# A GNN kernel's last message-passing hop: the order of work inside its slots is changed on three engines

### What does this kernel compute?

```python
h = jnp.maximum(_layernorm(x), 0.0)
x = x + L2(h)                     # 6 steps: agg = segment_sum(x[row], col); x = x + relu(agg / deg @ Wh.T + bh)
h = jnp.maximum(_layernorm(x), 0.0)
x = x + L3(h)

def L3(x, edge_index, W1, b1, W2, b2):
    # norm = dinv[src] * dinv[dst], self loops included
    def gcn_conv(x, W, b):
        h = x @ W
        return segment_sum(norm[:, None] * h[src], dst) + b
    h = jnp.tanh(gcn_conv(x, W1, b1))
    return gcn_conv(h, W2, b2)
```

### What was edited?

In the last hop's slots, TensorE does the output product of the slot in front's first iteration and the transposes of its own first iteration ahead of the pair's transposes, and the other output product right behind those. ScalarE does the tanh of the slot in front first, and the pair's tanh ahead of the square root of its first normalization. VectorE does the first messages and the first `end_rows` ahead of the pair's sums and statistics, and the second `end_rows` and messages directly behind the first `sums`. In the hop's first slot there is nothing in front; there the second messages alone move up on VectorE, and the pair's tanh on ScalarE. The last slot has no pair, and nothing of one from the slot in front.

```diff
--- before.py
+++ after.py
@@ -1966,12 +1966,19 @@
             late = None
             for sl in slots:
                 j, its = sl.pair, sl.its
+                ended = its and its[0] > F0
+                if ended:
+                    end_prod(its[0] - F0 - 2)
+                    hop_turn(its[0])
                 if j is not None:
                     turn(j)
                 if j is not None and MIX < j <= D0:
                     x3(j - 1)
-                for i in its[:1]:
-                    hop_turn(i)
+                if ended:
+                    end_prod(its[1] - F0 - 2)
+                else:
+                    for i in its[:1]:
+                        hop_turn(i)
                 if late is not None:
                     turn2(late)
                     prod(late)
@@ -1979,9 +1986,6 @@
                     hop_prod(i)
                 if late is not None:
                     rows(late)
-                for i in its:
-                    if i >= F0 + 2:
-                        end_prod(i - F0 - 2)
                 for i in its[1:]:
                     hop_turn(i)
                 if j is not None and is_d(j):
@@ -2060,8 +2064,15 @@
                 if its and its[0] == F0:
                     pn.act_std(act, IT - 1)
                     end_norm(IT - 1)
+                last_hop = its and its[0] >= F0
+                if last_hop:
+                    for i in its:
+                        if i >= F0 + 2:
+                            end_tanh(i - F0 - 2)
                 if late is not None:
                     h(late)
+                    if last_hop:
+                        tanh(late)
                 if j is not None:
                     ln1.act_std(act, j)
                 if j is not None and MIX < j <= D0:
@@ -2070,11 +2081,8 @@
                     if LASTW < i < F0:
                         pn.act_std(act, i - LASTW - 1)
                         end_norm(i - LASTW - 1)
-                if late is not None:
+                if late is not None and not last_hop:
                     tanh(late)
-                for i in its:
-                    if i >= F0 + 2:
-                        end_tanh(i - F0 - 2)
                 if j is not None:
                     z(j + 1)
                     norm1(j)
@@ -2229,14 +2237,21 @@
                 last_hop = its and its[0] >= F0
                 if last_hop and its[0] == F0:
                     end_rstd(IT - 1)
+                if last_hop and its[0] > F0:
+                    messages(its[0])
+                    end_rows(its[0] - F0 - 2)
                 if j is not None:
                     x2(j)
                     if MIX < j <= D0:
                         stats2(j - 1)
-                if last_hop:
+                if last_hop and its[0] == F0:
                     messages(its[0])
                 for i in its[:1]:
                     sums(i)
+                if last_hop:
+                    if its[0] > F0:
+                        end_rows(its[1] - F0 - 2)
+                    messages(its[1])
                 if j is not None:
                     ln1.dve_rstd(dve, j)
                     if MIX < j <= D0:
@@ -2252,14 +2267,8 @@
                         end_scale(i)
                     if LASTW <= i < F0:
                         end_stats(i - LASTW)
-                if last_hop:
-                    if its[0] > F0:
-                        end_rows(its[0] - F0 - 2)
-                    messages(its[1])
                 if late is not None:
                     rows_out(late)
-                if last_hop and its[0] > F0:
-                    end_rows(its[1] - F0 - 2)
                 for i in its[1:]:
                     sums(i)
                 if j is not None and is_d(j):
```

### Where does the old version spend its time?

The page is one execution under the profiler, slowest core; times in us unless marked ns, Lnnn a source line. Parts: engine busy times, 40 slices in busy tenths (PEclk is TensorE's granted clock), DMA queues, the critical chain, the costliest instruction groups (busy, mean ns, idle before and its releaser), DMA issues. The chain is left out here.

```text
span 3351.6 us, 45814 instructions
## 1 busy us (share of the span) xinstructions
PE 2541.4 (76%) x11055; PEld 1547.8 (46%) x11055; DVE 2147.3 (64%) x7980; ACT 2002.6 (60%) x4381; POOL 1436.5 (43%) x1507
## 2 busy tenths in 40 slices
PE   5788777877677889999994576888888887765740
PEld 2555444565555645545552223545555554443520
DVE  6656777787986623333335545878787887875630
ACT  1789777766776645555555655666666665643410
POOL 6577665364525500000000004656556565544466
PEclk8899888999888989999996667999998998776875
DMA  4677555456656633333446655555555554424211
GB/s 98 187 207 218 143 159 149 145 165 185 191 176 179 181 114 133 137 138 135 135 135 191 213 199 170 167 152 173 161 157 170 160 165 144 123 80 121 77 57 41
DMA packets 528965, 504.90 MB, mean 151 GB/s; under 512 B 58706, under 2 KB 389955, under 8 KB 528616
## 3 DMA queue, kind: packets, MB, share of 16 engines
q1 hardware_dynamic: 477388, 415.73, 38.8%
q0 software_dynamic: 47184, 85.73, 10.3%
q10 hardware_dynamic: 4172, 0.99, 0.1%
HBM read 246.45 MB, written 260.27 MB: 151 GB/s over the span
## 5 line engine op out<-in xcount | busy, mean ns | idle before, releaser
L1835 POOL DMA_INDIRECT h_G<-step_tab,row_i x294 | 284.2, 967 | 452.7 <-DMA step_tab<-l_NR 249.5
L1835 POOL DMA_INDIRECT h_M<-step_tab,row_i x294 | 285.4, 971 | 182.4 <-PE h_P L1936 103.8
L796 PE MATMUL a_PA<-a_H,w 128*128 128x512 f32 x504 | 273.7, 673 | 92.1 <-ACT a_H L960 88.5
L1559 DVE TENSOR_SCALAR b_Y<-b_BP,col 128x512 f32<-128x512 f32 x148 | 109.9, 742 | 354.6 <-PE b_BP L1513 354.6
L208 ACT ACTIVATE l_ln_sd<-l_ln_mv,lneps 128x8 f32<-128x8 f32 (+1 forms) x136 | 41.0, 301 | 398.3 <-DVE l_ln_mv L2140 353.4
L1541 ACT ACTIVATE b_Z<-b_BQ,bn 128x512 f32<-128x512 f32 x148 | 115.0, 777 | 257.4 <-PE b_BQ L1505 257.2
L1513 PE MATMUL b_BP<-b_Z,w 128*128 128x512 f32 x592 | 266.3, 593 | 0.0
L1601 POOL TENSOR_TENSOR b_d<-b_d,neghalf 128x1 f32<-128x1 f32 x1 | 0.6, 565 | 592.6 <-DVE b_d L1592 592.6
L2176 DVE TENSOR_TENSOR_SCAN h_T<-keep,h_T,h_P 128x512 f32<-128x512 bf16 x196 | 223.2, 1139 | 22.8 <-PE h_P L1936 13.3
L270 POOL DMA_INDIRECT h_G<-msg_tab,row_i x147 | 143.1, 973 | 217.6 <-issue 113.0
L239 ACT ACTIVATE a_HI<-a_X,a_ln_nm,a_ln_rs 128x128 f32<-128x128 f32 x490 | 200.9, 484 | 23.7 <-DVE a_ln_nm L222 23.7
(11 more groups left out here) (384 smaller groups left out, 6573.6 us busy)
## 6 DMA issues: line engine op xcount, KB each, us to landing
b_HI<-hin_tab SPq DMA_DIRECT2D x148, 256.0 KB, 2.8
y_tab<-b_Y SPq DMA_DIRECT2D x148, 256.0 KB, 2.0
l_Y<-y_tab SPq DMA_DIRECT2D x148, 256.0 KB, 3.9
l_X<-x_tab SPq DMA_DIRECT2D x148, 256.0 KB
x_tab<-a_X SPq DMA_DIRECT2D x112, 256.0 KB
hin_tab<-a_HI SPq DMA_DIRECT2D x112, 256.0 KB
a_XR<-in_x SPq DMA_DIRECT2D x97, 256.0 KB, 4.3
out_rows<-l_O SPq DMA_DIRECT2D x97, 256.0 KB, 2.6
```

The source lines that it names most:

```text
L796: nc.tensor.matmul(PA[b][:, 0:nt * P], w[:, :], h[b][:, 0:nt, :].rearrange("p t d -> p (t d)"), start=True, stop=True).then_inc(done, 1)
L1559: nc.vector.tensor_scalar(Y[b][:, :], BP[b][:, :], col[:, C_B12:C_B12 + 1], None, ALU.add).then_inc(b_y, 1)
L1835: pool.indirect_dma_start(out=GR_[i % 2][b][:, k, :], out_offset=None, in_=table[:, :], in_offset=bass.IndirectOffsetOnAxis(ap=row_i[:, t ...
```

### What were the times without the change?

| | before |
|---|---|
| median of 3 runs | 3354.52 us |
| profiled execution's own time | 3353.41 us |
| its span | 3351.6 us |
| busy PE / DVE / ACT / POOL, share of the span | 76% / 64% / 60% / 43% |
| granted TensorE clock, mean | 0.866 of full speed |
| the 98 scatters at the end, busy POOL | 95.7 us (976 ns each) |

### What was predicted before the run?

The prediction took a chain across engines, not one engine, as the bound. About 4 us for each of four slots, 2 us for the first and 2 us for the sixth made 20 us more: 3374 us, range 3361 to 3386.

### Did it help?

The kernel now needs 0.76% more time.

The changed kernel took 3383.37 us, the median of 10 runs (3377.07 to 3392.16), beside 3359.15 us for the kernel before (3351.66 to 3363.37, 10 runs). The ratio is 1.0076, with a 95% interval from 1.0064 to 1.0087: slower by 24.2 us.

What follows compares the result with a forecast made beforehand.

Steps and rivals of the forecast that it cites:

- About 4 us for each of four slots: Last hop, second statistics to second statistics: each of four slots was forecast about 4 us longer than 30.8 us.
- The walk-through: One last-hop slot followed with the stretch's durations: 33 us at full clock, 36.5 us with TensorE slow, against 30.8 us.
- The slow case: Last-hop slot where TensorE runs slow after its idle time: 36.5 us, against 33 us at full clock.
- 2 us for the first slot and 2 us for the sixth: Last hop: 2 us more in the first slot, whose scaling waits for the second gather, and 2 us in the sixth.
- The rival: Late pair's chain overlaps better; the freed 7.16 us wait shortens five slots by about 3 us each: 3340 us; faster 0.08.

### Why was the prediction right, and where it was off?

The time came out inside the range that was stated, 3361 to 3386 us. The main cause of the loss is the place of the pair's work behind the output product, above all on VectorE. In the changed kernel VectorE waits 6.88 us for the output product before it can do the first `end_rows`, and the pair's sums and statistics, for which it had time in that wait, stand behind them. The pair's remaining work moves back with these: the late pair's transposes begin 22.97 us into a slot, where they began at 11.1 us before the change. With the pair's transposes put back to TensorE's front, and its sums and first statistics back ahead of the `end_rows`, the four slots from the first second statistics of the hop to the fifth took 121.5 us instead of 146.5 us, and the kernel was 3.4 us above the kernel before instead of 24.2 us. With the transposes alone put back they still took 139.7 us, and the kernel was 19.8 us above.

- **No engine's busy time limits a slot; a chain across engines does.** Right. VectorE's busy time in a slot is 19.80 us after and 20.04 us before, and the slot grew from 30.76 to 35.90 us.
- **The output product can't start before about 10.5 us into the slot, since its tanh stands behind the normalization and a table load.** Right: 10.44 us in the slot that was read closest, 10.4 to 12.2 us in the four. The load took 1.28 us in this trace, and the tanh began 1.32 us after the normalization's end (3110.65 to 3111.97 us). The Trainium skill, "ScalarE: Activation LUTs", section "What ACT_TABLE_LOAD costs", gives about 1.28 us for the load and 1.38 us more for a drain. The trace agrees with the first and shows no room for the second here; the measurement decides.
- **The pair's sums and the scan queue behind it, and the late pair's transposes start at 22 to 24 us instead of 11.1 us.** Right in the main: sums at 16.3 to 18.9 us, transposes at 23.0 to 25.6 us in the four slots. In its new order VectorE has nothing that it may take in the 6.88 us. The Trainium skill, "PSUM — Partial Sum Buffer", section "Engine vs sequencer instructions", has the queues of ScalarE, VectorE and GpSimd as strictly first in, first out; the traces agree, since with the transposes alone put back these ended at 3107.38 us, and the sums still began behind the `end_rows`, at 3119.87 us.
- **About 4 us for each of four slots.** The mechanism was right, the size was off: they cost 4.8, 5.4, 6.6 and 4.9 us, 21.75 us in all. The walk-through gave 33 us for a slot at full clock and 36.5 us with TensorE slow after its idle time, and the sum took the middle. Measured were 35.6 to 37.6 us: TensorE stands idle at two points of each slot, 7.0 to 8.3 us ahead of the output product and 3.7 to 4.1 us ahead of the late transposes, and the late pair's products took 2.65 to 3.78 us behind the second gap, against 1.98 us in each of the four slots with the pair put back, where there was no such gap. The slow case was the normal one.
- **2 us for the first slot and 2 us for the sixth.** 1.1 and 1.8 us. In the first slot VectorE does wait for the second gather ahead of the scaling, as was said (2.56 and 3.06 us in the trace).
- **The rival: the wait of 7.16 us ahead of the scaling of the sums, which the change takes away, shortens each slot by 3 us.** It didn't happen, but there is a small gain in the change that the pair's place hid: with the pair put back in front, the four slots took 3.2 us less than before, 0.8 us each. The first and the sixth slot gave back 3.4 us of it (25.46 instead of 24.11 us, 27.48 instead of 25.44 us), so the hop came out at 320.3 us against 319.9 us.

Two rivals for the cause were tried, and neither accounts for the loss by itself. With the late pair's transposes and product moved ahead of the output product, so that they don't wait for the bank, 17.5 us of the hop's 24.9 us were left; in the four slots 11.6 us of 21.75 us. ScalarE's new order alone, on the kernel before, left the four slots as they were; what it costs, 3.4 us, is in the sixth slot. Both are parts of the loop in the changed kernel all the same: VectorE stands idle there for another 6.54 us until ScalarE has the square root of the pair's first statistics, which the new order puts behind the late pair's tanh. With the pair put back this wait was 3.89 us, and with the late pair moved it was gone. What ScalarE's order is worth in the changed kernel isn't shown, as the changed kernel with ScalarE's old order wasn't run.

Open is a small remainder: in the kernels that change back or take over one part, the medians lie 2 to 4 us further above the kernel before than their hops are longer in the profile (with the pair in front 3.4 us against 0.4 us, with ScalarE's part alone 6.0 against 3.6). It may be no more than spread: each hop's difference lies within the 95% interval of its kernel's ratio, and the profiled executions reach the hop, ahead of everything that differs between the kernels, at 3031.7 to 3042.5 us.

### What carries over to other kernels?

When an instruction is moved to the head of an engine's queue, look up when its own input is ready in the slot, and what then stands behind it: everything queued behind inherits its wait. A wait that the profile shows is a place to put independent work, and work that filled such a gap shouldn't be moved behind the thing waited for. Where TensorE's clock falls behind a gap, as it did here, count the wait twice: as the gap, and as the slower products after it.

### What was not expected of the hardware?

The clock took part of the loss, and moving the pair back brought it back. In one slot of the changed kernel the part from the late pair's transposes to the next second statistics begins at the lower level of the clock (the granted clock is the sixth figure behind the length, counts in brackets aside: 0.50 and then 1.00):

```profile
3125.27:3130.90 5.63, 5.63 (x13) 3.33 (x14) 1.39 (x3) 1.92 (x4) 1.44 (x2) 0.50 0.10 26
...
3130.90:3138.20 7.30, 7.06 (x34) 3.93 (x34) 4.87 (x9) 6.72 (x13) 1.68 (x2) 1.00 0.32 97
```

These 12.93 us are 10.61 us, all at 1.00, in a slot of the kernel with the pair's transposes, sums and first statistics put back in front, with the same instructions in that part but for small shifts. What differs just before is what TensorE did: in each of the four slots of the changed kernel it stood idle for 3.7 to 4.1 us ahead of this part, and with the pair put back for 0.3 us at most. Over the four slots these parts take 49.8 and 42.7 us, 7.1 us of the 25.0 us between the two kernels. Not all of that is loss against the kernel before, where the late pair's products took 2.7 to 2.9 us in these slots, against 2.65 to 3.78 us in the changed kernel and 1.98 us with the pair put back.
